# A graph convolution on one Trainium2 core: rings of eight, one comparison for four one-hot tiles, and the gate applied to the gathered rows on ScalarE

**Profile.** How to read it: one execution, slowest core, us unless ns; L and a number is a source line. 1 busy time by engine, 2 the same in 40 slices (tenths; PEclk the granted TensorE clock), 3 DMA queues, 4 the chain that set the end, 5 groups by cost and what they waited for, 6 DMA issues and landing times. The chain is left out here.

```text
span 16161.3 us, 179370 instructions
## 1 busy us (share of the span) xinstructions
PE 7528.3 (47%) x32950; PEld 6029.8 (37%) x32951; DVE 9695.1 (60%) x33227; ACT 3320.5 (21%) x9601; POOL 9239.5 (57%) x8701
## 2 busy tenths in 40 slices
PE   4933333346666666666566664333333343333331
PEld 3200000035555555555555564322222242222221
DVE  2966666656666666666666675555555555555556
ACT  0000000024444444444444440011111100000000
POOL 0077777766656666666666640366666606666663
PEclk8555555566666666766767675555555565555555
DMA  5022222222222222222222230112111311121113
GB/s 213 4 45 45 44 45 45 45 49 47 47 47 45 46 46 46 47 47 46 45 47 46 47 48 28 36 43 44 43 43 43 43 28 43 43 44 43 43 43 40
DMA packets 879818, 760.91 MB, mean 47 GB/s; under 512 B 661170, under 2 KB 714894, under 8 KB 879408
## 3 DMA queue, kind: packets, MB, share of 16 engines
q0 software_dynamic: 333120, 527.87, 16.4%
q1 hardware_dynamic: 518304, 169.68, 4.3%
q10 hardware_dynamic: 28368, 63.08, 1.0%
HBM read 601.47 MB, written 154.83 MB: 47 GB/s over the span
## 5 line engine op out<-in xcount | busy, mean ns | idle before, releaser
L1249 POOL DMA_INDIRECT c_g<-ltab,c_rec x3520 | 3352.3, 952 | 2902.3 <-issue 1105.2
L1283 PE MATMUL c_psA<-c_g,c_hot 128*128 128x128 f32 x7040 | 1821.9, 440 | 3602.8 <-DVE c_hot L1328 1976.8
L1283 PEld LDWEIGHTS c_psA<-c_g,c_hot 128*128 128x128 f32 x7040 | 1567.1, 328 | 3857.6 <-DVE acc L1325 2874.4
L667 POOL DMA_INDIRECT a_g<-kvtab,a_rec x1760 | 1747.9, 993 | 1974.3 <-DMA a_rec<-rec 1400.6
L408 POOL DMA_INDIRECT rec<-b_recs,b_slot x1700 | 2043.3, 1202 | 963.8 <-issue 958.4
L675 POOL DMA_INDIRECT rec<-a_out_rec x1700 | 2077.3, 1222 | 531.4 <-issue 517.0
L1303 DVE SCALAR_TENSOR_TENSOR c_junk<-iota,c_rec,regA 128x128 f32<-128x128 f32 x3520 | 1058.2, 349 | 1258.3 <-issue 910.0
L1325 DVE TENSOR_TENSOR acc<-acc,c_psA 128x128 f32 x3520 | 996.2, 283 | 1081.0 <-issue 913.4
L1328 DVE TENSOR_SCALAR c_hot<-iota,c_rec,c_gate 128x128 f32<-128x128 f32 x3520 | 1247.6, 357 | 0.0
L1257 ACT COPY c_rec<-c_records 128x8 f32 (+1 forms) x880 | 173.2, 197 | 4905.5 <-DVE c_hot L1328 2652.2
L449 PE MATMUL b_ps_pos<-b_hot,b_before 125*125 125x490 bf16 x680 | 423.9, 668 | 1600.7 <-DVE b_hot L475 1531.1
(11 more groups left out here) (176 smaller groups left out, 15164.8 us busy)
## 6 DMA issues: line engine op xcount, KB each, us to landing
rec<-n_fill ACTq DMA_DIRECT2D x4, 14960.0 KB
a_rec<-rec SPq DMA_DIRECT2D x220, 272.0 KB
c_g<-ltab,c_rec POOLq DMA_INDIRECT x3520
b_recs<-in_edge_attr SPq DMA_DIRECT2D x340, 156.2 KB
a_g<-kvtab,a_rec POOLq DMA_INDIRECT x1760
rec<-b_recs,b_slot POOLq DMA_INDIRECT x1700
rec<-a_out_rec POOLq DMA_INDIRECT x1700
ltab<-s_trow SPq DMA_DIRECT2D x28, 451.5 KB
```

What stands on the lines that cost most here:

```text
L667: nc.gpsimd.indirect_dma_start(out=g[r][:, j, :], out_offset=None, in_=kvtab, in_offset=bass.IndirectOffsetOnAxis(idx, 0)).then_inc(gather ...
L1249: nc.gpsimd.indirect_dma_start(out=g[r][:, j, :], out_offset=None, in_=ltab, in_offset=bass.IndirectOffsetOnAxis(rec[r][:, j, 0:1].bitcast ...
L1283: m = nc.tensor.matmul(psA[r][:, j * D:(j + 1) * D], hot[r % 2][:, j, :], g[r][:, j, 0:D], start=True, stop=True)
```

**Timings so far.**

- time, median of 3 (lowest to highest): 13897.31 us (13895.1 to 13897.95)
- profiled execution: span of its trace (it has no other time of its own): 16161.3 us
- PE busy: 7528.3 us (47%)
- DVE busy: 9695.1 us (60%)
- ACT busy: 3320.5 us (21%)
- POOL busy: 9239.5 us (57%)
- two convolutions: indirect DMAs / 128x128 matmuls of L1283: 3,520 / 7,040 instructions

**Computes.**

```python
h = x
total = x
for l in range(L):                       # L = 2
    f1 = h[row]
    f2 = h[col]
    a1 = leaky(f1 @ nb_w[l] + nb_b[l])
    a2 = leaky(f2 @ self_w[l] + self_b[l])
    w = jnp.concatenate([a1, a2], axis=1) @ att_w[l] + att_b[l]
    mask = jax.nn.sigmoid(w[:, 0])
    support = h @ gcn_w[l]
    msg = mask[:, None] * support[col]
    out = jax.ops.segment_sum(msg, row, num_segments=N) + gcn_b[l]
    h = jax.nn.relu(out)
    total = total + h
```

**Patch.** Rings of `rec`, `g`, `psA` and the semaphores `gathered` have eight sets in place of four, `hot` four in place of two, and the loops' bodies hold eight quads. DVE builds the four one-hot matrices of a quad with one comparison and without the gate, in the turn of the quad's logits. ACT multiplies the gate onto the gathered rows with four operations per quad, after the sigmoid, and signals `scaled`, for which PE now waits too. DVE adds quad q-2's results in turn q, each addition behind a logit operation. ACT refills `rec` without a wait for `hot_ready`.

```diff
-    rec = [sb(f"rec{k}", [P, 4, R1]) for k in range(4)]
-    g = [sb(f"g{k}", [P, 4, LR]) for k in range(4)]
-    junk = sb("junk", [P, 8, P])
+    rec = [sb(f"rec{k}", [P, 4, R1]) for k in range(RING)]
+    g = [sb(f"g{k}", [P, 4, LR]) for k in range(RING)]
+    hot = [sb(f"hot{k}", [P, 4, P]) for k in range(4)]
+    junk = sb("junk", [P, 4, P])
     z = [sb(f"z{k}", [P, 4]) for k in range(2)]
     gate_in = [sb(f"gate_in{k}", [P, 4]) for k in range(2)]
     gate = [sb(f"gate{k}", [P, 4]) for k in range(2)]
-    hot = [sb(f"hot{k}", [P, 4, P]) for k in range(2)]
-    psA = [st.enter_context(nc.psum_tensor(pre + f"psA{k}", [P, 512], F32)) for k in range(4)]
+    psA = [st.enter_context(nc.psum_tensor(pre + f"psA{k}", [P, 512], F32)) for k in range(RING)]
     table_in, records_in, rec_ready, turn_begun = sem("table_in"), sem("records_in"), sem("rec_ready"), sem("turn_begun")
-    gathered = [sem(f"gathered{k}") for k in range(4)]
-    z_ready, gate_in_ready, gate_ready, hot_ready, sum_ready, added = (
-        sem("z_ready"), sem("gate_in_ready"), sem("gate_ready"), sem("hot_ready"), sem("sum_ready"), sem("added"))
+    gathered = [sem(f"gathered{k}") for k in range(RING)]
+    hot_ready, z_ready, gate_in_ready, gate_ready, scaled, sum_ready, added = (
+        sem("hot_ready"), sem("z_ready"), sem("gate_in_ready"), sem("gate_ready"), sem("scaled"), sem("sum_ready"), sem("added"))
     block = st.enter_context(nc.Block())
+
+    def rounds(eng, peel, total, body):
+        for q in range(peel):
+            body(q, q % RING, q // RING)
+        turns_ = (total - peel) // RING
+        with eng.Fori(0, turns_) as i:
+            for r in range(RING):
+                body(RING * i + (peel + r), (peel + r) % RING, i + (peel + r) // RING)
+        for q in range(peel + RING * turns_, total):
+            body(q, q % RING, q // RING)
 
     @block.sync
     def _(sp):
@@ -1239,107 +1250,99 @@
 
     @block.gpsimd
     def _(pool):
-        def body(q, r):
+        def body(q, r, k):
 
             pool.wait_ge(rec_ready, q + 1)
-            if is_loop(q) or q >= 4:
-                pool.wait_ge(sum_ready, q - 3)
+            if is_loop(q) or q >= RING:
+                pool.wait_ge(sum_ready, q - (RING - 1))
             pool.sem_inc(turn_begun, 1)
             for j in range(4):
                 nc.gpsimd.indirect_dma_start(out=g[r][:, j, :], out_offset=None, in_=ltab,
                                              in_offset=bass.IndirectOffsetOnAxis(rec[r][:, j, 0:1].bitcast(U32), 0)).then_inc(gathered[r], 16)
 
-        run_steps(pool, 4, QUADS, body)
+        rounds(pool, RING, QUADS, body)
 
     @block.scalar
     def _(act):
         def take(q, r):
             nc.scalar.copy(rec[r][:], records[:, bass.ds(4 * q, 4), :]).then_inc(rec_ready, 1)
 
-        def body(q, r):
+        def body(q, r, k):
             act.wait_ge(gate_in_ready, q + 1)
             nc.scalar.activation(gate[r % 2][:], gate_in[r % 2][:], ACT.Sigmoid).then_inc(gate_ready, 1)
-            if is_loop(q) or q + 4 < QUADS:
-                act.wait_ge(hot_ready, q + 1)
-                take(q + 4, r)
+            if is_loop(q) or q + RING < QUADS:
+                take(q + RING, r)
+            act.wait_ge(gate_ready, q + 1)
+            for j in range(4):
+                m = nc.scalar.activation(g[r][:, j, 0:D], g[r][:, j, 0:D], ACT.Copy, scale=gate[r % 2][:, j:j + 1])
+            m.then_inc(scaled, 1)
 
         act.wait_ge(records_in, 16)
-        for q in range(4):
+        for q in range(RING):
             take(q, q)
-        last = QUADS - 4
-        with act.Fori(0, last // 4) as i:
-            for r in range(4):
-                body(4 * i + r, r)
+        last = QUADS - RING
+        with act.Fori(0, last // RING) as i:
+            for r in range(RING):
+                body(RING * i + r, r, i)
         for q in range(last, QUADS):
-            body(q, q % 4)
+            body(q, q % RING, q // RING)
 
     @block.tensor
     def _(pe):
-        def body(q, r):
+        def body(q, r, k):
             pe.wait_ge(hot_ready, q + 1)
-            if is_loop(q) or q >= 4:
-                pe.wait_ge(added, 4 * q - 11)
+            pe.wait_ge(scaled, q + 1)
+            if is_loop(q) or q >= RING:
+                pe.wait_ge(added, 4 * q - (4 * RING - 5))
             for j in range(4):
-                m = nc.tensor.matmul(psA[r][:, j * D:(j + 1) * D], hot[r % 2][:, j, :], g[r][:, j, 0:D], start=True, stop=True)
+                m = nc.tensor.matmul(psA[r][:, j * D:(j + 1) * D], hot[r % 4][:, j, :], g[r][:, j, 0:D], start=True, stop=True)
             m.then_inc(sum_ready, 1)
 
-        run_steps(pe, 4, QUADS, body)
+        rounds(pe, RING, QUADS, body)
 
     @block.vector
     def _(dve):
         def buckets(q):
-            dve.wait_ge(table_in, 16)
             _, bs = nc.values_load_multi_w_load_instructions(brow[0:1, bass.ds(4 * q, 4)], engines=[mybir.EngineType.DVE],
                                                              min_val=0, max_val=NB - 1, skip_runtime_bounds_check_because="the table is clamped to the last bucket")
             return bs
 
-        def gates(q, r, k):
-
-            bs = buckets(q)
-            dve.wait_ge(gathered[r], 64 * k + 64)
+        def body(q, r, k):
+
+            gates = is_loop(q) or q < QUADS
+            adds = is_loop(q) or q >= 2
+            if gates:
+                bz = buckets(q)
+            if adds:
+                ba = buckets(q - 2)
+            if gates:
+                dve.wait_ge(gathered[r], 64 * k + 64)
+                if is_loop(q) or q >= 4:
+                    dve.wait_ge(sum_ready, q - 3)
+                nc.vector.tensor_tensor(hot[r % 4][:], rec[r][:, :, 1:2].broadcast_to([P, 4, P]),
+                                        c["iota"][:].unsqueeze(1).broadcast_to([P, 4, P]), ALU.is_equal).then_inc(hot_ready, 1)
+            if adds:
+                dve.wait_ge(sum_ready, q - 1)
             for j in range(4):
-
-                s1 = s1_all[:, bass.ds(bs[j], 1), :].rearrange("p o d -> p (o d)")
-                m = nc.vector.scalar_tensor_tensor(junk[:, 4 * (r % 2) + j, :], c["iota"][:], rec[r][:, j, 1:2], s1,
-                                                   ALU.is_equal, ALU.mult, accum_out=z[r % 2][:, j:j + 1])
-            m.then_inc(z_ready, 1)
-            dve.wait_ge(z_ready, q + 1)
-            nc.vector.tensor_tensor(gate_in[r % 2][:], z[r % 2][:], g[r][:, :, D], ALU.add).then_inc(gate_in_ready, 1)
-
-        def body(q, r, k):
-
-
-            if is_loop(q) or q < QUADS:
-                gates(q, r, k)
-            spreads = is_loop(q) or 1 <= q <= QUADS
-            adds = is_loop(q) or q >= 3
-            if adds:
-                bs = buckets(q - 3)
-                dve.wait_ge(sum_ready, q - 2)
-            if spreads:
-                dve.wait_ge(gate_ready, q)
-            for j in range(4):
+                if gates:
+                    s1 = s1_all[:, bass.ds(bz[j], 1), :].rearrange("p o d -> p (o d)")
+                    m = nc.vector.scalar_tensor_tensor(junk[:, j, :], c["iota"][:], rec[r][:, j, 1:2], s1,
+                                                       ALU.is_equal, ALU.mult, accum_out=z[r % 2][:, j:j + 1])
+                    if j == 3:
+                        m.then_inc(z_ready, 1)
                 if adds:
-                    dve.wait_ge(added, 4 * (q - 3) + (j + 1))
-                    at = acc[:, bass.ds(bs[j], 1), 0:D].rearrange("p o d -> p (o d)")
-                    nc.vector.tensor_tensor(at, at, psA[(r - 3) % 4][:, j * D:(j + 1) * D], ALU.add).then_inc(added, 1)
-                if spreads:
-                    p = (r - 1) % 4
-                    m = nc.vector.tensor_scalar(hot[p % 2][:, j, :], c["iota"][:], rec[p][:, j, 1:2],
-                                                gate[p % 2][:, j:j + 1], ALU.is_equal, ALU.mult)
-            if spreads:
-                m.then_inc(hot_ready, 1)
+                    dve.wait_ge(added, 4 * (q - 2) + (j + 1))
+                    at = acc[:, bass.ds(ba[j], 1), 0:D].rearrange("p o d -> p (o d)")
+                    nc.vector.tensor_tensor(at, at, psA[(r - 2) % RING][:, j * D:(j + 1) * D], ALU.add).then_inc(added, 1)
+            if gates:
+                dve.wait_ge(z_ready, q + 1)
+                nc.vector.tensor_tensor(gate_in[r % 2][:], z[r % 2][:], g[r][:, :, D], ALU.add).then_inc(gate_in_ready, 1)
 
         dve.wait_ge(table_in, 16)
         dve.sem_inc(added, 1)
-        for q in range(3):
-            body(q, q, 0)
-        fours = (QUADS - 3) // 4
-        with dve.Fori(0, fours) as i:
-            for r in range(4):
-                body(4 * i + (3 + r), (3 + r) % 4, i + (3 + r) // 4)
-        for q in range(3 + 4 * fours, QUADS + 3):
-            body(q, q % 4, q // 4)
+        rounds(dve, 4, QUADS, body)
+        for q in range(QUADS, QUADS + 2):
+            body(q, q % RING, q // RING)
 
 
 _INS = ["x", "src", "dst", "edge_attr_64", "edge_weight", "node_vec"] + [
```

(1 more changed line is left out.)

**Predicted.** POOL's gathers were taken to bound the convolutions at 4,400 us, against at most some 4,600 us left by the other stages; of a gain between nothing and about 200 us, 130 us was taken from 13,897 us: 13,767 us, range 13,450 to 13,920 us.

**After the run.** The edit hardly moved the run time (+0.13%).

| | before | after |
|---|---|---|
| time, median of 20 runs each, same chip | 13893.75 us (13887.62 to 13898.23) | 13912.85 us (13905.45 to 13917.53) |
| ratio after to before, 95% interval | | 1.0013 (1.0007 to 1.0019) |
| profiled execution: span | 16161.3 us | 13904.7 us |
| DVE busy | 9695.1 us | 9026.8 us |
| ACT busy | 3320.5 us | 4309.9 us |

The account below looks back on a forecast made before the run.

Parts of the forecast that it names:

- POOL's gathers are the floor of the convolutions: Convolution stages: four gathers per quad, 1.25 us each, make 5.0 us; 440 quads twice make 4,400 us.
- About 1.1 us per quad: Convolutions in the trace: 6.1 us per quad against 5.0 us, partly POOL waiting at a quad's start for earlier matmuls.
- the subtraction that sized the gain: Untraced 13,897 us less other stages' 7,400 and 1,900 us leaves convolutions at most 4,600 us: gain up to about 200 us.
- The deeper ring would keep DVE's gaps from POOL: Convolutions: eight sets let POOL run seven quads ahead, about 20 us more slack, so DVE's gaps miss it.
- DVE's turn would stay near 4 us: Convolutions: four one-hot operations of 0.355 us become one of 0.6 us; DVE's turn per quad stays near 4 us.
- The way to lose that was named: DVE's new wait for matmuls two quads before: 0.3 us more per quad over 880 quads, 14,160 us; slower: 0.13.

**Why the prediction was wrong.**

It gave 13,767 us, 130 us less than before, and 13,912.85 us were measured, 19 us more. The range of 13,450 to 13,920 us held that time; the direction was missed. A quad is four tiles of edges; the logit operation is DVE's 128x128 comparison with an accumulated product, four per quad; the comparison is the one wide 128x512 operation that makes the changed kernel's one-hot matrices.

**POOL's gathers are the floor of the convolutions: right.** A gather takes 0.944 us, the next follows 0.30 us later, so 440 quads of four gathers take 2,200 us. With one gather in four left out, the changed kernel got faster by about 1,110 us, all that 880 gathers cost.

**About 1.1 us per quad was said to be lost above the floor in the trace: true of that trace alone.** Its span was 16,161 us for a kernel that takes 13,894 us. Profiled again, at a span of 13,895 us, the kernel before issued 798 gathers in 1,000 us, 1.253 us each: at the floor. DVE idled in wait for gathered rows in every turn, 1.1 us of 5.0. The unchanged attention stage gave a sign when the two first profiles were laid side by side: its gathers lasted 6,315 us in one and 4,954 us in the other.

**The main cause of the missing gain: the gathers on POOL already set the pace, and next to nothing was to be gained above it.** The step that failed is the subtraction that sized the gain. The prediction put the other stages at 7,400 us for three more groups of indirect transfers and 1,900 us for the node stages, which left the two convolutions "at most some 4,600 us", up to 200 us above the floor of 4,400 us, and it took 130 us from that bound. Profiled again, the other stages took 9,441 us instead of 9,300, and a convolution 2,227 us from first to last gather, together 4,454 us. Of the 54 us above 4,400 us some 36 us were waits of POOL at the ends of the two convolutions, for quads of unused tiles whose rows land every 6.1 to 7.4 us. Rings of eight alone, put into the kernel before, removed those waits and left the time as it was (ratio 1.0003, 0.9994 to 1.0012): the last gather was issued 18.8 us earlier, and DVE's last addition came as late as before, since it waits for the landings all the same.

**The deeper ring would keep DVE's gaps from POOL, and DVE's turn would stay near 4 us: the first off the path, the second wrong in size.** The turn fell to about 2.6 us of work (5.0 us less 2.4 us of waiting for rows). With three gathers per quad instead of four, where POOL's floor is 3.76 us, the changed kernel took 12,806 us and the kernel before 13,170 us, 364 us more. With four gathers the floor is 5.0 us and both kernels reach it.

**The way to lose that was named, 0.3 us more per quad for the new chain from ACT's sigmoid and multiplications through the matmuls: it didn't happen.** In the changed kernel DVE waits 2.4 us per turn for gathered rows, and not for the matmuls.

**What makes it slower, which the prediction lacked: the third gather of each quad grew from 0.953 to 0.994 us on average.** 379 gathers of the changed kernel start 0.10 to 0.15 us into a logit operation of DVE and take 1.04 us instead of 0.944; the kernel before has 26 such. At the 1,680th of its 1,760 gathers, ahead of the slow tail of unused tiles, each convolution is 10 us later, of which the tail gives back 4; so the traces show 12 of the 19 us, and 10 us is where the interval of the measurement begins. The prediction had no term for what DVE's operations do to POOL's gathers. With a needless fill of 0.165 us put ahead of the changed kernel's comparison, so that these starts miss each other, the third gather took 0.953 us and the kernel ran at 0.9988 (0.9979 to 0.9997) of the time of before instead of 1.0013. So where its starts don't collide the change does gain something, about 18 us of the 130 forecast. With the comparison moved to the end of the turn, the fourth gather started inside it, took 1.14 us on average, and the kernel ran at 1.0129 (1.0114 to 1.0145) of the time of before.

The logit operation and the comparison read both inputs from SBUF; gathers that start as an addition does, which reads one of its inputs from PSUM, take 0.943 to 0.944 us. The Trainium skill, page "SBUF — State Buffer", section "Who interferes with whom", states that a DVE instruction with two SBUF inputs contends with a GpSimd instruction that reads SBUF, since its second input comes through an interface that the two share. The traces agree, if the gather reads its indices there, which no run shows: 1.25 us instead of 0.944 us inside the comparison, 1.04 us inside a logit operation. Two wide inputs aren't needed for it, though: the one-hot operation of the kernel before reads one 128x128 input and two values per partition, and the 134 gathers that start 0.15 to 0.20 us into it take 0.987 us. The same page, in its section "SBUF: two separate sides", says that the loser is blocked for the winner's whole instruction. Where the gather loses, the traces agree: it is held until DVE's operation is over (its loss is the rest of that operation at its start less 0.11 to 0.14 us). In the other direction they don't: a logit operation that loses takes 0.385 us instead of 0.345 us on average, though the gather it lost to goes on for another 0.9 us.

**What to carry to other kernels.**

Before a gain is read from a trace, set its span against the time without the profiler; if they differ by much, its idle time is not to be counted as room. A bound got by subtracting estimates of all other stages isn't an estimate of the gain: an error of 1.5% in them (141 us of 9,441) was as large as the whole forecast. Ask which engine's own issue rate sets the pace, and count what a change takes off that engine: here it took nothing off POOL, and everything that it did for DVE became slack. Where an engine at the limit shares something with a neighbour, the order and timing of the neighbour's operations decide small differences, and less work there isn't always better.

**What the runs showed of the hardware.**

- An indirect gather on GpSimd and a DVE operation on SBUF inputs hold each other up, by who comes first. A gather that starts 0.10 to 0.15 us into a 128x128 logit operation takes 1.01 to 1.07 us instead of 0.944 us, in every case in the traces of all these kernels. One that starts 0.05 to 0.10 us into it mostly goes on unharmed, and the operation takes 0.385 us instead of 0.345 us. From 0.20 us on next to nothing is paid (0.948 us). A gather that starts 0.2 to 0.3 us into the 128x512 comparison takes 1.25 us.
- A held gather is held until DVE's operation ends: what it loses is the rest of that operation at its start, less 0.11 to 0.14 us, in a logit operation, in the wide comparison, and in the one-hot operation of the kernel before, which has one 128x128 input. Additions with an input from PSUM hold no gather (0.943 to 0.944 us).
- Gathers of unused tiles, which all fetch row 0, land slower than they are issued: a quad of them every 6.1 to 7.4 us, while POOL issues one in 5.0 us. In the changed kernel the lag from the issue of a quad's last gather to DVE's turn grows from 2.6 us to 23 us over the last 14 quads; in the kernel before it stops at about 10 us, and with rings of eight alone it grows to 28 us, yet the convolution takes 2,246 us to the end of its last addition in both.
- One profiled execution had a span 16% longer (16,161 us) than the next one of the same kernel (13,895 us), and showed waits, among them DVE gaps of about 1 us with no cause seen, that a normal execution doesn't have. What stretched it isn't shown.
